# Two attention scores in one PSUM tile of two banks, and one exponential for both

### What does this kernel compute?

```python
q, k, v = (to_heads(q), to_heads(k), to_heads(v))     # (B*8, 1024, 32)
attn = jax.nn.softmax(jnp.einsum('bnd,bmd->bnm', q, k) / jnp.sqrt(jnp.float32(hd)), axis=-1)
attn_out = jnp.einsum('bnm,bmd->bnd', attn, v)
...
out = alpha * attn_out + (1.0 - alpha) * v_diff        # v_diff: three diffusion steps on v
out = jnp.einsum('bchw,oc->bohw', out, proj_w) + proj_b[None, :, None, None]
...
t = t + _L1_attn_ref(_ln_t(t), ...)                    # window attention over 7 tokens
t = t + _L1_ffn_ref(_ln_t(t), ...)                     # 8 experts of three layers
```

### Which lines change?

The two score banks, number 2 and 3, become one tile of 1024 columns. The two counters of the scores become one pair: TensorE waits once per unit, before the first score, until the whole tile is free, and signals once, after the second score. ScalarE takes one exponential of 1024 columns and signals once. Other uses of the two banks (`v`, `fold`, `diffuse`) keep their own counters, and waits at the borders between the uses are put in place. The core of the diff:

```diff
-        bank = [... nc.psum_tensor(f"bank{k}", [P, HALF], F32) ... for k in range(8)]
+        bank = [... nc.psum_tensor(f"bank{k}", [P, HALF], F32) ... for k in range(2)]
+        score_banks = ctx.enter_context(nc.psum_tensor("score_banks", [P, 2 * HALF], F32))
+        bank += [score_banks[:, 0:HALF], score_banks[:, HALF:2 * HALF]]
+        bank += [... nc.psum_tensor(f"bank{k}", [P, HALF], F32) ... for k in range(4, 8)]
...
+        S = Uses(sem("scores_ready"), sem("scores_free"), score_banks, [divmod(n, UNITS) for n in range(ALL_UNITS)])
...
             def project_v(b, g):
+                if g == 0 and b > 0:
+                    S.wait_drained(pe, b - 1, (PAIRS - 1, UNITS - 1))
                 T[g % 2].wait_free(pe, b, ("v", g))
...
                 k = 2 * pair + half
-                for ab in range(2):
-                    T[ab].wait_drained(pe, b, ("score", pair, u))
+                S.wait_drained(pe, b, (pair, u))
...
-                    T[ab].wait_free(pe, b, ("score", pair, u))
-                    pe.matmul(T[ab].tile[:, :], stack[s][0:STACK, 1, t * P:(t + 1) * P],
-                              stack[s][0:STACK, 0, half * HALF:(half + 1) * HALF], start=True, stop=True)\
-                        .then_inc(T[ab].ready, 1)
+                    if (pair, u, ab) == (0, 0, 0):
+                        for k in range(2):
+                            T[k].wait_drained(pe, b, ("diffuse", CT - 1, k))
+                    if ab == 0:
+                        S.wait_free(pe, b, (pair, u))
+                    last = pe.matmul(score_banks[:, ab * HALF:(ab + 1) * HALF], stack[s][0:STACK, 1, t * P:(t + 1) * P],
+                              stack[s][0:STACK, 0, half * HALF:(half + 1) * HALF], start=True, stop=True)
+                last.then_inc(S.ready, 1)
...
                 act.wait_ge(prob_used, FREE + b * ALL_UNITS + max(pair * UNITS + u - 3, 0))
-                for ab in range(2):
-                    T[ab].wait_ready(act, b, ("score", pair, u))
-                    act.activation(prob[:, u % 4, ab, :], T[ab].tile[:, :], ACT.Exp, scale=HEAD_SCALE)\
-                        .then_inc(T[ab].free, 1)
+                S.wait_ready(act, b, (pair, u))
+                act.activation(prob[:, u % 4].rearrange("p h n -> p (h n)"), score_banks[:, :], ACT.Exp, scale=HEAD_SCALE).then_inc(S.free, 1)
```

More of the change, by code:

```diff
@@ L306, in attention_phase @@
         bqk = over("window_bias_product", [P, CT], F32, room_at + 8 * CT * C + 1024)
-        bank = [ctx.enter_context(nc.psum_tensor(f"bank{k}", [P, HALF], F32)) for k in range(8)]
+        bank = [ctx.enter_context(nc.psum_tensor(f"bank{k}", [P, HALF], F32)) for k in range(2)]
+        score_banks = ctx.enter_context(nc.psum_tensor("score_banks", [P, 2 * HALF], F32))
+        bank += [score_banks[:, 0:HALF], score_banks[:, HALF:2 * HALF]]
+        bank += [ctx.enter_context(nc.psum_tensor(f"bank{k}", [P, HALF], F32)) for k in range(4, 8)]
         def split_store(eng, hi, lo, src, s_hi, n):
@@ L399, in score_keys @@
                     keys[s].append(("diffuse", c, s))
-            for n in range(ALL_UNITS):
-                for ab in range(2):
-                    keys[ab].append(("score", n // UNITS, n % UNITS))
             return keys
@@ L557, in turn @@
                         shift_out(b, 2 * pair + 2 + ab)
-                    T[1].wait_drained(sp, b, ("score", pair, UNITS - 1))
+                    S.wait_drained(sp, b, (pair, UNITS - 1))
                     for s in (2 * pair, 2 * pair + 1):
@@ L609, in _ @@
             turn(B - 1, True, False)
-            T[1].wait_drained(sp, B - 1, ("score", PAIRS - 1, UNITS - 1))
+            S.wait_drained(sp, B - 1, (PAIRS - 1, UNITS - 1))
             for e in TAIL_WEIGHTS:
@@ L734, in turn @@
                     sum_normed(b - 1)
-            for s in [u.free for u in M + T + Q + K] + [mixl_made, prob_used, mix_made, rowmax_made,
+            for s in [u.free for u in (*M, *T, S, *Q, *K)] + [mixl_made, prob_used, mix_made, rowmax_made,
                                                  attended_out, feat_done]:
@@ L1072, in tail_project @@
                 if j < 2:
-                    T[j].wait_drained(pe, B - 1, ("score", PAIRS - 1, UNITS - 1))
+                    S.wait_drained(pe, B - 1, (PAIRS - 1, UNITS - 1))
                 else:
```

### Where does the old version spend its time?

How to read it: one execution, slowest core, us unless ns; L and a number is a source line. 1 busy time by engine, 2 the same in 40 slices (tenths; PEclk the granted TensorE clock), 3 DMA queues, 4 the chain that set the end, 5 groups by cost and what they waited for, 6 DMA issues and landing times. The chain is left out here.

```text
span 2953.3 us, 41414 instructions
## 1 busy us (share of the span) xinstructions
PE 2806.1 (95%) x14360; PEld 1845.5 (62%) x14360; DVE 1738.6 (59%) x3134; ACT 1607.3 (54%) x2825; POOL 464.9 (16%) x333
## 2 busy tenths in 40 slices
PE   5899999999999999999999998999999999999998
PEld 4434555555555555455456445678888888888886
DVE  4554665565655655655655544456666666666665
ACT  1454565655655665665655565445555555555554
POOL 3121222222222222222223024000000000000000
PEclk8999999999999999999999999899999999999999
DMA  4112114114114113123122133000000000011000
GB/s 112 35 24 58 37 23 114 24 23 115 23 23 115 23 40 99 23 44 94 23 44 80 23 90 104 29 29 29 22 36 7 36 7 36 14 36 36 7 22 14
DMA packets 40498, 130.51 MB, mean 44 GB/s; under 512 B 6776, under 2 KB 16128, under 8 KB 35072
## 3 DMA queue, kind: packets, MB, share of 16 engines
q1 hardware_dynamic: 36112, 112.59, 14.0%
q0 software_dynamic: 4208, 15.73, 2.0%
HBM read 43.89 MB, written 33.55 MB: 26 GB/s over the span
## 5 line engine op out<-in xcount | busy, mean ns | idle before, releaser
L1480 DVE TENSOR_REDUCE row_max<-bank 128x1 f32<-128x512 f32 x1024 | 661.0, 686 | 491.0 <-PE bank L823 488.3
L1229 ACT ACTIVATE prob<-bank 128x512 f32<-128x512 f32 x1024 | 555.9, 595 | 292.5 <-PE bank L876 287.6
L856 PE MATMUL bank<-prob,v 128*32 128x512 f32 x2048 | 511.2, 621 | 0.0
L856 PE MATMUL bank<-prob,ones 128*32 128x512 f32 x2048 | 510.5, 621 | 0.0
L823 PE MATMUL bank<-stack 96*128 96x512 f32 x1024 | 427.3, 475 | 47.6 <-DVE row_max L1480 24.9
L876 PE MATMUL bank<-stack 98*128 98x512 f32 x1024 | 380.1, 441 | 20.7 <-ACT prob L1229 15.7
L823 PEld LDWEIGHTS bank<-stack 96*128 96x128 f32 x1024 | 178.6, 193 | 312.6 <-DVE row_max L1480 138.8
L1965 ACT ACTIVATE z<-z,norm_shift,norm_scale 128x512 f32<-128x512 f32 x256 | 199.5, 779 | 265.9 <-DVE h_lo L2015 261.4
L1954 ACT ACTIVATE z<-z,norm_shift,norm_scale 128x512 f32<-128x512 f32 x256 | 199.2, 778 | 231.0 <-DVE h_lo L2000 166.0
L2000 DVE TENSOR_TENSOR h_lo<-z,h_hi 128x512 fp32r<-128x512 f32 x256 | 176.6, 690 | 230.5 <-ACT h_hi L1956 230.4
L876 PEld LDWEIGHTS bank<-stack 98*128 98x128 f32 x1024 | 189.6, 193 | 121.7 <-ACT prob L1229 57.8
(11 more groups left out here) (237 smaller groups left out, 4521.6 us busy)
## 6 DMA issues: line engine op xcount, KB each, us to landing
stack<-qk_parts SPq DMA_DIRECT2D x192, 256.0 KB, 4.9
xin<-x SPq DMA_DIRECT2D x8, 1024.0 KB, 5.9
x<-x SPq DMA_DIRECT2D x8, 1024.0 KB, 5.0
tokens_after_attention<-x SPq DMA_DIRECT2D x8, 1024.0 KB, 3.9
x_normed<-tokens_normed SPq DMA_DIRECT2D x8, 1024.0 KB, 5.0
tokens<-tokens_after_attention SPq DMA_DIRECT2D x8, 1024.0 KB, 4.8
out<-tokens POOLq DMA_DIRECT2D x16, 512.0 KB, 3.2
normed_sum_over_batches<-xn_padded POOLq DMA_DIRECT2D x7, 1024.0 KB, 12.4
```

The lines of the kernel that those rows point to most:

```text
L856: last = pe.matmul(O[half][col:col + HD, :], ones[:, 0:HD] if i else v[:, t, h * HD:(h + 1) * HD], prob[:, u % 4, ab, :], start=t == 0, st ...
L1229: act.activation(prob[:, u % 4, ab, :], T[ab].tile[:, :], ACT.Exp, scale=HEAD_SCALE)\
L1480: dve.tensor_reduce(mx[:, h % 2, t, half:half + 1], M[half].tile[:, :], AXX, ALU.max).then_inc(M[half].free, 1)
```

### What were the times without the change?

| What | Before |
| --- | --- |
| Median time of 3 runs | 2958.66 us |
| Profiled execution, its own time | 2954.91 us |
| Profiled execution, span | 2953.3 us |
| TensorE busy | 2806.1 us (95%) |
| VectorE busy | 1738.6 us (59%) |
| ScalarE busy | 1607.3 us (54%) |
| Granted TensorE clock, mean | 0.973 |
| Scores on TensorE (L876) | 1024 matmuls, 380.1 us, the last at 1788.4 us |
| Exponentials on ScalarE (L1229) | 1024, 555.9 us, mean 595 ns |
| Attended products on TensorE (L856) | 4096 matmuls, 1021.7 us in sum, several at a time |

### What was expected?

TensorE's fixed order in the attention phase was taken as the limit, not ScalarE. Near 100 places losing 0.39 us each gave 39 us, taken as 34 us where ScalarE was late anyway: 2992 us, range 2952 to 3020.

### What happened to the run time?

New time over old: 1.0049, so close to no change.

The changed kernel took 2972.91 us, the median of 6 runs (2967.08 to 2977.05), against 2959.84 us for 6 runs of the kernel before: 13.1 us more, a ratio of 1.0049 with a 95% interval of 1.0028 to 1.0070. It is slower, by much less than the 33 us that were forecast. The time lies inside the stated range of 2952 to 3020 us, in its lower half.

What follows compares the result with a forecast made beforehand.

Steps and rivals of the forecast that it cites:

- the 34 us forecast: Attention phase: near 100 places at 0.39 us give 39 us, lowered to 34 us where ScalarE was late anyway.
- a place with little other work: Between an even unit's scores and the next unit's, where less than about 1.2 us of other matmuls stands.
- forecast 1.74: Score line: the next pair of scores is released only about 1.74 us after the unit's first score.
- forecast 0.39: Places with little filler: the next unit's second score leaves at 1.97 against 1.58 us, 0.39 us lost each.
- 13 places per image: Attention phase: 13 of 32 even places per image have little filler by the schedule, near 100 in all.
- the 156 waits: TensorE's waits for ScalarE at the score line, 73.5 us in all, said to fit the near 100 places.
- The way to the other side: Attention phase: ScalarE's backlog sets the end in most units, 41 us saved, near 2918 us; chance of over 0.5% faster 0.13.
- ScalarE's 0.08 us a unit: Exponentials: one of 1024 columns takes 1.01 us against 1.09 us for the pair, saving about 0.08 us a unit.

### Why was the prediction half wrong?

The change took 13.1 us more: holding both score banks for one exponential cost 27 to 31 us at an equal clock, not far from the 34 us forecast, and TensorE's clock, which fell less often after the change, paid back some 15 us (it ran at half speed for 30 us less), which was not forecast.

- **The main cause of the cost: both banks are held by ScalarE until one exponential over both is done.** This was forecast and is shown. In a place with little other work the next first score left 1.75 us after the unit's first (forecast 1.74) where it had left at 1.08 us, and the work behind the two scores began 0.41 us later (forecast 0.39). With the shared handshake kept but an exponential of half the columns (0.60 instead of 1.02 us) the loss was gone: 2948.20 us. With two exponentials under the shared handshake it grew: 2984.57 us. With only the late start in the kernel before (ScalarE waits for both scores, but each bank is still released by itself) it took 2969.45 us. At an equal clock that is a half to two thirds of the cost; the late release, by subtraction the rest, was not run alone.

- **The size at an equal clock: right, a little high.** Forecast were 34 us, from 13 places per image. Span times granted clock rose by 26.6 us, from 2873.6 to 2900.2 us, and by 29 to 31 us in the medians of all runs. The two traces show 12 such places per image, and 3.7 us lost in an image apart from two units in which the clock changed. When TensorE's lulls were filled in both kernels with repeated matmuls, so that the granted clocks were 0.9845 and 0.9825, the two were 31.8 us apart, 2946.53 and 2978.33 us. Some of the agreement is luck: the second score, from which the 0.39 us were worked out, left at 2.08 us and not at 1.97, and the work behind it followed sooner than before; and the 156 waits that were said to fit the count of places are 126 of weight loads and 30 of matmuls, no count of places.

- **The step that failed: the sum let every microsecond of waiting through to the end, at an unchanged clock of TensorE.** The forecast thereby put the clock at nothing, without a reason; measured were 13.1 us. The granted clock was 0.975 to 0.978 in the runs of the changed kernel and 0.966 to 0.977 in those of the kernel before (medians 0.9765, and 0.972 and 0.971). The lower level, 1.2 of 2.4 GHz, was granted for 159 us of the kernel before and for 129 us of the changed one, and 20 of the 30 us lie in one stretch of work, the units 12 to 19 of images 2 to 7 (a unit is the two score tiles of one tile of keys). This stretch took 163.2 us before and 153.9 us after, although one takes 25.3 and 25.1 us when the clock is full; the clock fell in four of the six images before and in two after. The work just before the fall at unit 12 was row scores and group means that waited for VectorE. In the changed kernel the waits come a few units earlier and are taken out of that wait, 0.78 to 0.79 us for the group means before and 0.37 us after, in each of the six images. With the lulls filled, the clock no longer fell in this stretch in either kernel, and the distance grew from 13.1 to 31.8 us: these lulls hold most of the difference in clock. That the moved wait makes the falls fewer rests on this and on the traces of six kernels (the two and four variants of them), in which a wait of 0.04 us was followed by no fall and one of about 0.8 us by a fall in four or five of six images; why the same wait is followed by a fall in one image and not in the next stays open, and so do the 6 us of the lower clock that went in the experts. The Trainium skill, page "TensorE: Matmul & The Clock Gate", section "What's actually happening", says that "the default state is throttled, and activity releases the throttle". The filled lulls agree: 0.971 became 0.9845 in the kernel before.

- **A first explanation that fell:** that TensorE's clock rises because it waits more. With eight short exponentials in place of the one it waited far more, 3056.44 us, and the clock stayed at 0.967 to 0.973. The falls at units 12 and 13 were gone, and new ones came at units 17, 59 and 60. What counts is where the waits lie.

- **The way to the other side, a gain through ScalarE's 0.08 us a unit:** it did not come. ScalarE was busy 32.8 us less (1607.3 to 1574.5 us) and the time rose; the exponentials waited longer for the scores, 386.7 instead of 287.6 us. That ScalarE's busy time was not what limits was right.

### What carries over to other kernels?

Joining two buffers to save an instruction on an engine that does not limit turns two overlapped handshakes into one that alternates; price it at the places where the limiting engine has nothing else to do, from the start of the first producer to the release of the last buffer. Then compare two kernels at an equal granted clock (span times clock, or runs of equal clock) before judging a difference as small as this one. Where TensorE idles in short lulls behind another engine, look at the granted clock of the stretch that follows, since here a wait shorter by 0.4 us went with fewer falls of the clock.

### What did the runs show of the hardware that was not expected?

- More work on TensorE made the kernel before faster: with 180 matmuls more, repeated where it waited for VectorE, the time fell to 0.9962 (95% interval 0.9948 to 0.9975) of the kernel before, 2946.53 against 2958.01 us, as the granted clock rose from 0.971 to 0.9845.
- The spread of one kernel's runs follows the clock: the kernel before took 2965.0 us at 0.969 and 2946.29 us at 0.977. At 0.975 two of its runs took 2948.5 and 2946.73 us, and two of the changed kernel 2977.05 and 2975.74 us, about 29 us apart.
- One exponential of 1024 columns over two PSUM banks took 1021 ns, against 1.09 us for two of 512 one behind the other and 1.47 us for eight of 128.
